# Flamingo block on one core: first output projection with head weights stationary, attention biases added to x by GpSimd

## What was changed

The first projection now holds `M[:, h, :]` stationary and streams a whole half of the tokens (512 or 384 columns) past it, 16 heads into one PSUM bank. The result stands feature by token, so ScalarE copies it to `oT` and TensorE transposes it into another bank tile by tile; the first half's transposes come after a quarter of the second half's heads. The bias matmuls of both attentions go. Instead both bias rows are loaded to all partitions, GpSimd multiplies them by the gates and adds them to `x`, each after the LayerNorm that reads the old `x`.

```diff
+        out_bias = sb("out_bias", [P, 2, D])
...
+            sp.dma_start(out_bias[:, :, :].rearrange("p a d -> p (a d)"), a["rows"][:, 0:2 * D].to_broadcast([P, 2 * D])).then_inc(small_loaded, 16)
...
@@ GpSimd, ahead of the loop over the samples of the first attention
+            def add_bias(which):
+
+                nc.gpsimd.tensor_tensor(x[:, :, :], x[:, :, :], out_bias[:, which:which + 1, :].to_broadcast([P, NT, D]), ALU.add).then_inc(bias_added, 1)
+
+            pool.wait_ge(ac_bank_free, 3)
+            nc.gpsimd.tensor_tensor(out_bias[:, :, :], out_bias[:, :, :], tg[:, 0:4:2].unsqueeze(2).to_broadcast([P, 2, D]), ALU.mult).then_inc(bias_gated, 1)
+            pool.wait_ge(bias_gated, 1)
+            pool.wait_ge(xn_done, 2)
+            add_bias(0)
             with pool.Fori(0, B // SLOTS - 1) as i:
...
@@ GpSimd, ahead of the loop over the samples of the second attention
+            pool.wait_ge(xn_done, 6)
+            add_bias(1)
...
@@ TensorE, first projection
-            for j, (t0, nt) in enumerate(HALVES):
+
+            def project0(j, heads):
+
+                t0, nt = HALVES[j]
+                for h in heads:
+                    mm = pe.matmul(PS[j][:, 0:nt * P], M[:, h, :], qk_v[:, h, t0 * P:(t0 + nt) * P], start=(h == 0), stop=(h == H - 1))
+                return mm
+
+            def turn_output(j):
+
+                t0, nt = HALVES[j]
+                pe.wait_ge(oT0_kept, j + 1)
                 for t in range(nt):
-                    dst = PS[j][:, t * P:(t + 1) * P]
-                    for h in range(H):
-                        pe.matmul(dst, qk_v[:, h, (t0 + t) * P:(t0 + t + 1) * P], M[:, h, :], start=(h == 0), stop=False)
-                    mm = add_row(dst, rows[:, 0:D], D)
+                    mm = pe.transpose(PS[2 + j][:, t * P:(t + 1) * P], oT[:, (t0 + t) * P:(t0 + t + 1) * P], ident[:, :])
                 mm.then_inc(o_done, 1)
 
+            project0(0, range(H)).then_inc(oT0_done, 1)
+            project0(1, range(H // 4))
+            turn_output(0)
+            project0(1, range(H // 4, H)).then_inc(oT0_done, 1)
+            turn_output(1)
...
@@ TensorE, second projection
-                    pe.matmul(dst, oT[:, (t0 + t) * P:(t0 + t + 1) * P], wo1[:, :], start=True, stop=False)
-                    mm = add_row(dst, rows[:, D:2 * D], D)
+                    mm = pe.matmul(dst, oT[:, (t0 + t) * P:(t0 + t + 1) * P], wo1[:, :], start=True, stop=True)
                 mm.then_inc(o_done, 1)
...
@@ ScalarE, behind the loop of the first attention
+            for j, (t0, nt) in enumerate(HALVES):
+                act.wait_ge(oT0_done, j + 1)
+                nc.scalar.copy(oT[:, t0 * P:(t0 + nt) * P], PS[j][:, 0:nt * P]).then_inc(oT0_kept, 1)
             norm_parts(1)
...
@@ VectorE
             def add_attention0(j):
                 dve.wait_ge(o_done, j + 1)
-                return add_gated(PS[j][:, 0:HALVES[j][1] * P], j, 0)
+                dve.wait_ge(bias_added, 1)
+                return add_gated(PS[2 + j][:, 0:HALVES[j][1] * P], j, 0)
...
             def add_attention1(j):
                 dve.wait_ge(o_done, 2 + j + 1)
+                dve.wait_ge(bias_added, 2)
                 return add_gated(PS[2 + j][:, 0:HALVES[j][1] * P], j, 2)
```

More of the change, by code:

```diff
@@ L271, in build @@
         o_done = sem("o_done")
+        oT0_done, oT0_kept = sem("oT0_done"), sem("oT0_kept")
+        bias_gated, bias_added = sem("bias_gated"), sem("bias_added")
         x_new = sem("x_new")
@@ L526, in expand @@
                                         ALU.mult).then_inc(signal, 1)
-            pool.wait_ge(small_loaded, 176)
+            pool.wait_ge(small_loaded, 192)
             pool.wait_ge(q1_kept, HG)
@@ L992, in _ @@
                 nc.scalar.copy(qk_t[:, h, half * 448:(half + 1) * 448], PS[n % 4][:, 0:448]).then_inc(qk_kept[0], 1)
-            act.wait_ge(small_loaded, 176)
+            act.wait_ge(small_loaded, 192)
             nc.scalar.activation(tg[:, 0:2], gates[:, 0:2], ACT.Tanh).then_inc(ac_bank_free, 1)
@@ L1222, in _ @@
                 nc.vector.tensor_reduce(own_rows[:, half:half + 1], ident[:, half * PAIRK:(half + 1) * PAIRK], AX, ALU.add)
-            dve.wait_ge(small_loaded, 176)
+            dve.wait_ge(small_loaded, 192)
             nc.vector.tensor_copy(pick[:, :], pick_f[:, :])
```

## What the kernel has to compute

```python
x = x + jnp.tanh(g_xattn[0]) * _L0_xattn_ref(_layernorm(x), ctx, ...)   # ends with: out @ Wout + bout
x = x + jnp.tanh(g_ffn[0])   * _L0_ffn_ref(_layernorm(x), ...)
x = x + jnp.tanh(g_xattn[1]) * _L1_xattn_ref(_layernorm(x), ctx, ...)   # ends with: out @ Wout + bout
x = x + jnp.tanh(g_ffn[1])   * _L1_ffn_ref(_layernorm(x), ...)
```

## Baseline

| | |
|---|---|
| median of 3 runs | 764.71 us (759.21 to 766.63) |
| profiled execution, its own time | 760.77 us |
| its span in the profile | 759.1 us |
| PE busy | 697.5 us (92%) |
| DVE busy | 441.5 us (58%) |
| ACT busy | 343.1 us (45%) |
| POOL busy | 240.7 us (32%) |
| share of PE in the chain that ended last | 85% |
| matmuls of line 673 (first projection) in that chain | 4% |

### Profiler output for the unedited kernel

One profiled execution on the slowest core, in us unless ns is written; L12 is line 12 of the kernel. 1 busy time (PEld: TensorE's weight loads), 2 busy tenths in 40 slices (PEclk: granted clock), 3 DMA queues, 4 the chain that ended last, 5 costly groups with the idle time before them and its releaser, 6 DMA issues.

```text
span 759.1 us, 16694 instructions
## 1 busy us (share of the span) xinstructions
PE 697.5 (92%) x6193; PEld 515.1 (68%) x6193; DVE 441.5 (58%) x948; ACT 343.1 (45%) x515; POOL 240.7 (32%) x209
## 2 busy tenths in 40 slices
PE   4979999898799779999999999999999999998695
PEld 3559898887566534777777777777777778554242
DVE  3465655203445669566666666666676677224877
ACT  2325554311145330555565555655566555341252
POOL 3123221001411020445465455554555550000222
PEclk9989999679599975999999999999999999996898
DMA  8627877300029601577677776777767762200000
GB/s 239 212 88 248 283 259 237 122 1 1 0 72 254 190 0 43 137 206 202 178 212 201 211 196 180 210 200 214 194 172 219 208 164 70 87 1 0 1 0 24
DMA packets 40154, 108.86 MB, mean 143 GB/s; under 512 B 6525, under 2 KB 8106, under 8 KB 40122
## 3 DMA queue, kind: packets, MB, share of 16 engines
q1 hardware_dynamic: 33210, 83.25, 41.2%
q0 software_dynamic: 6912, 25.17, 8.6%
HBM read 82.62 MB, written 25.72 MB: 143 GB/s over the span
## 4 chain that ended last, share of the span: by engine, by line
PE 85%; DVE 8%; DMA 2%; ACT 2%; issue 1%; SPq 1%; ACTq 0%
PE bank L813 13%; PE bank L793 12%; PE wide L806 11%; PE wide L631 7%; PE wide L732 7%; PE wide L728 7%; PE bank L673 4%; PE bank L604 3%; PE bank L617 3%; PE wide L934 3%; PE bank L800 2%; DVE mx L1363 2%; PE wide L708 2%; PE bank L700 2%; PE bank L693 2%; ACT p L1077 1%
## 5 line engine op out<-in xcount | busy, mean ns | idle before, releaser
L1363 DVE TENSOR_REDUCE mx<-bank 112x1 f32<-112x512 f32 x384 | 237.9, 683 | 109.9 <-PE bank L793 109.8
L1077 ACT ACTIVATE p<-wide 128x896 f32<-128x896 f32 x192 | 165.8, 915 | 64.6 <-PE wide L806 62.2
L793 PE MATMUL bank<-kstack,qm 97*112 97x512 f32 x384 | 164.5, 477 | 2.7 <-DVE q L1357 1.4
L806 PEld LDWEIGHTS wide<-qs,kstack 128*128 128x128 f32 x768 | 114.4, 194 | 17.4 <-ACT p L1077 3.7
L806 PE MATMUL wide<-qs,kstack 128*128 128x224 f32 x768 | 117.1, 277 | 1.6 <-ACT p L1077 1.6
L813 PE MATMUL bank<-p,V 128*32 128x168 f32 (+1 forms) x2304 | 110.6, 297 | 0.5 <-ACT p L1077 0.3
L813 PEld LDWEIGHTS bank<-p,V 128*32 128x32 f32 x2304 | 78.6, 109 | 32.1 <-issue 21.6
L793 PEld LDWEIGHTS bank<-kstack,qm 97*112 97x112 f32 x384 | 67.8, 185 | 35.0 <-issue 21.5
L515 POOL TENSOR_TENSOR k<-kf,zero 128x512 fp32r<-128x512 f32 x40 | 41.4, 1036 | 148.7 <-ACT kf L1083 148.7
L631 PE MATMUL wide<-p0T,ctxn 108*128 108x64 f32 x448 | 59.7, 296 | 4.3 <-DMA ctxn<-in_ctxn 1.9
L631 PEld LDWEIGHTS wide<-p0T,ctxn 108*128 108x128 f32 x448 | 57.4, 211 | 7.5 <-issue 7.5
(11 more groups left out here) (173 smaller groups left out, 799.7 us busy)
## 6 DMA issues: line engine op xcount, KB each, us to landing
kstack<-k_rows SPq DMA_DIRECT2D x144, 256.0 KB
ctxT<-in_ctxT SPq DMA_DIRECT2D x32, 768.0 KB, 5.7
k_rows<-k POOLq DMA_DIRECT2D x48, 512.0 KB, 3.3
ctxn<-in_ctxn SPq DMA_DIRECT2D x16, 756.0 KB
w<-in_w SPq DMA_DIRECT2D x3, 512.0 KB
f<-in_f SPq DMA_DIRECT2D x2, 768.0 KB
kstack<-mask_rows SPq DMA_DIRECT2D x48, 8.0 KB
qs<-negmT SPq DMA_DIRECT2D x48, 1.0 KB
```

The source lines that it names most:

```text
L793: pe.matmul(psum[0:PQ, :], q, kstack[s][0:MAX_ROW, pair // 2, c * 512:(c + 1) * 512], start=True, stop=True).then_inc(m1_done, 1)
L806: mm = pe.matmul(wide[slot][:, g // 2, (g % 2) * QCOLS:(g % 2 + 1) * QCOLS], kstack[s][:, g, t * P:(t + 1) * P], qs[s][:, g, :, :], start= ...
L1077: nc.scalar.activation(p1[t % 4][:, :, :], wide[slot][:, :, 0:2 * QCOLS], ACT.Exp, scale=SCALE1).then_inc(exp1_done, 1)
L1363: nc.vector.tensor_reduce(mx3[:, pair, c:c + 1], MB[m % 3][0:PQ, :], AX, ALU.max).then_inc(m1_kept, 1)
```

## Forecast, written ahead of the run

The prediction took two short stretches to bound the change, where TensorE sets the end and then waits for a LayerNorm. Gains of 1.1 and 2.3 sum to 3.4 us of 764.7, so 761.3 us, range 755.5 to 766.5.

## Timing with the edit

Faster: a run takes 0.76% less time than it did.

The changed kernel takes 758.25 us (median of 20 runs, 751.86 to 763.74) against 764.42 us (20 runs, 758.02 to 773.38). The ratio is 0.9924 with a 95% interval of 0.9897 to 0.9952, so 5.8 us less, with an interval of 3.7 to 7.9 us (764.42 times one minus the ratio and its ends).

A forecast was written before the change was run, and what follows sets the result against it.

The forecast's parts named there:

- within 1%: Whole kernel: the case that the time changes by no more than 1% either way, chance 0.85.
- First attention: First projection: TensorE done 4.7 us earlier, but ScalarE's copy and table load precede the square root; 1.1 us gained.
- the 4.7 us: First projection: TensorE ends near 181.2 instead of near 185.9, a gain of 4.7 us before ScalarE's order.
- 24.1 us of wide matmuls: First projection: 16 float32 matmuls of 512 columns at 0.86 and 16 of 384 at 0.65 take 24.1 us.
- Second attention: Second projection: seven bias matmuls of about 0.42 go, first half's result 1.7 us earlier; 2.3 us gained.
- The wait of 0.58: Second attention: VectorE had waited 0.58 us more for the second half and is now the limit.
- GpSimd's additions: Additions of the biases to x: they fall in stretches where GpSimd idles and count as nothing.
- The way to slower: First projection: TensorE at half clock throughout adds 24.1 less 3.0 us, giving 782; over 1% slower had chance 0.05.

## Review

### Why the prediction was right, and which terms were mis-sized

The main cause of the gain is that the bias matmuls are gone. With both biases on GpSimd and the projection in its old form, the kernel took 756.67 us against 767.84 (ratio 0.9885, interval 0.9838 to 0.9931), no slower than the whole change (758.25 against 764.42, ratio 0.9924, interval 0.9897 to 0.9952). The projection with stationary head matrices has no part in the gain: from its first matmul to VectorE's update of the second half it took 31.13 us in the changed kernel and 27.39 us in the old form without bias matmuls; 0.8 us of that difference is the clock, which rose sooner there.

- **Size and direction.** Forecast were 761.3 us and 3.4 us gained; measured were 758.25 and 5.8 us (interval 3.7 to 7.9). The range of 755.5 to 766.5 and "within 1%" held. The two projection stretches give 1.17 and 3.22, together 4.4 us in the traces.
- **First attention: right mechanism, 1.1 us forecast, 1.17 measured.** The forecast was that TensorE would finish 4.7 us earlier but ScalarE, in order, would put the first half's square root behind the second half's copy and a table load, and that 1.1 us would be left. The traces show 32.30 us before and 31.13 after. Term by term, after the first matmul: TensorE was through with the heads after 27.73 us (27.55 forecast), and copy, table load and normalization took 3.4 us from there to the update (3.5 forecast). With the square root moved between the two copies the stretch fell to 28.72 us; less 0.16 for a clock that rose sooner, the order alone had cost about 2.2 us.
- **That the pair of traces shows it to a tenth is in part luck.** TensorE's clock stood at half for 6.1 and 6.0 us in these two, nearly alike, as the forecast had assumed. In three other traces of the old projection it did so for 3.7 to 5.5 us, and the same stretch took 31.15 to 32.01 us. Less half of the time at half clock, all four give 29.2 to 29.3 us against 28.1 in the changed kernel, so the gain of 1.1 stands.
- The Trainium skill, page "ScalarE: Activation LUTs", section "What ACT_TABLE_LOAD costs", gives about 1283 ns for one load; the trace agrees with 1.28 us. That section of the Trainium skill adds a drain of 1380 ns for each switch; the copy ends at 187.52, the load runs from 187.54 to 188.82 and the square root starts at 188.83, so none shows around the load here.
- **Where the 4.7 us came from: not seen.** The sum set 24.1 us of wide matmuls against the old loop with its bias rows, and so mixed the operand order and the bias rows. Taken apart: a pass of 128 columns with a fresh weight load costs 0.112 us, a pass of 512 columns 0.43, nearly the same per column. In the old loop a token tile began every 4.18 us (164.94 to 169.12); without the bias row 32 passes take 3.57. The seven bias rows, each at about 0.6 us, are nearly the whole of it. Turning the output then gave most of it back: of the 3.74 us by which the changed stretch is longer than the old form without bias matmuls, 2.2 are ScalarE's order, 0.8 the clock and the rest the copy and the transposes. The forecast of 4.7 also left out that the last three transposes wait for the second half's copy: TensorE's last one ended 28.84 us after the first matmul, only 3.4 us earlier than before. Behind ScalarE's order this cost nothing.
- The Trainium skill, page "TensorE: Matmul & The Clock Gate", section "Step-by-step: what each phase is for", states that weight loads are pulled ahead of running matmuls, so that the next weights load while this matmul runs. The trace agrees: in 17.31 us of the old loop, with a weight load for each 128 columns, the weight load was busy 17.16 and the matmul 17.31.
- **Second attention: right mechanism, 2.3 us forecast, 3.22 measured.** The mis-sized term is the bias matmul, taken from its row pitch as 0.42, four of them as 1.7 us ahead of the first update. The first update came 3.75 us after the first matmul before (682.59 to 686.34) and 1.19 after (684.43 to 685.62), 2.56 less. Before, projection and bias matmuls alternated, one of either every 0.42 us; alone, seven projection matmuls take 2.11 us, 0.30 each, so a bias matmul also slows its neighbour. And the clock fell to half at 685.5, inside the old stretch, which the forecast didn't name; in the changed kernel it stood at 1.00 throughout. That made 0.3 us of the 2.56: with only the load added the clock fell one matmul later, and the first update came after 3.44 us. The wait of 0.58 that VectorE loses was right, and VectorE is the limit now. That wait, too, goes back to the half clock by an estimate from the rows: at 0.42 us each the 14 matmuls would have ended near 688.4, before VectorE was free at 690.1.
- **GpSimd's additions: right to count as nothing.** The multiplication and the first addition ran from 44.03 to 46.80 us, ahead of GpSimd's next work at 48.73; the second ran from 282.78 for 2.09 us, and GpSimd then idled 26.51 us. The end behind the second stretch is 68.4 us in both kernels.
- **The way to slower didn't come.** TensorE stayed at half clock for about the first 6 us of the projection (granted clock 0.50 from 159.28 to 165.28, then 1.00), as before.
- **What stays open.** The time fell by 1.4 us more than the two stretches; with the second attention alone changed (761.80 us against 767.84) by 3.1 us more. Loading and gating the bias rows alone gave a ratio of 0.9998 (0.9959 to 1.0036), so a side effect of up to 2 or 3 us isn't excluded. The rest goes with the clock. Between the projections the traces differ by up to 4.4 us as the mean granted clock behind the first attention does: 494.02 us at 0.82, 496.07 to 496.63 at 0.80, 498.26 and 498.38 at 0.78. And over whole executions the mean granted clock was 0.925 with the second attention alone changed against 0.918 in the kernel before beside it, but 0.919 against 0.920 with the load alone. By an estimate the 5.2 us at half clock that left the second stretch explain about half of that 0.007. Why the clock was higher elsewhere, by chance or through the change, no run shows.

### What to carry to other kernels

A matmul with one row that adds a bias is priced by the loop's pitch with and without it, not by its own row; if another engine is idle ahead of time, add the bias there. Before turning operands around to save weight loads, see whether the pitch per column falls at all, and price the copy and the transposes back. An engine that works in order may hold up what is ready: here moving one small square root ahead of a copy took about 2.2 us off the stretch. And before two traces are compared, see how long each stood at half clock: the same old projection took 31.15 to 32.30 us by that alone.

### What the runs showed of the hardware

- A float32 pass of 128 columns with a new 128x128 weight load sustained 0.112 us at full granted clock, and 512 columns with one load took 0.43 us, 0.107 per 128 columns: loading weights four times as often cost about 4%.
- A bias matmul of one row lengthened a tile's 32 passes from 3.57 to 4.18 us, by as much as five to six full passes of the same loop.
- The granted clock rose from 0.50 to 1.00 at a varying point of the same work: the first 32 passes took 6.76, 6.47, 5.63 and 5.60 us in four traces of the same matmuls. The stretch between the projections followed the mean granted clock of its first 140 us: 494.02 us at 0.82, 496.07 to 496.63 at 0.80, 498.26 and 498.38 at 0.78.
- In every trace the normalization of the last three tiles behind the first projection took about 4.24 us while GpSimd ran a memset of 5.21 us, and 0.86 us in the second attention, where GpSimd ran none. No run here took the memset away, so that it causes the difference is argued and not shown.
